# A vision tower layer: rounding of the rotary angles moved between two engines

**Trace summary.** One profiled execution on the slowest core, in us unless ns is written; L12 is line 12 of the kernel. 1 busy time (PEld: TensorE's weight loads), 2 busy tenths in 40 slices (PEclk: granted clock), 3 DMA queues, 4 the chain that ended last, 5 costly groups with the idle time before them and its releaser, 6 DMA issues. The chain is left out here.

```text
span 1296.1 us, 29057 instructions
## 1 busy us (share of the span) xinstructions
PE 1170.7 (90%) x9822; PEld 1005.7 (78%) x9823; DVE 797.0 (61%) x1515; ACT 697.0 (54%) x1288; POOL 492.2 (38%) x531
## 2 busy tenths in 40 slices
PE   2698888898888899888768999999999999999998
PEld 1477777787777777777657899899999999999997
DVE  6578888887888888877837764333333333333332
ACT  2566655666655666655515775444444444444443
POOL 0323434323433333333300775144444444444421
PEclk9888888998888998888958999999999999999999
DMA  5111122221022222011212653123333333332325
GB/s 169 41 58 40 36 74 74 75 73 53 23 70 73 73 73 73 14 60 50 65 45 71 211 190 122 50 41 49 49 49 49 49 49 49 49 49 49 57 42 163
DMA packets 61987, 88.97 MB, mean 69 GB/s; under 512 B 8882, under 2 KB 52578, under 8 KB 61874
## 3 DMA queue, kind: packets, MB, share of 16 engines
q1 hardware_dynamic: 44290, 65.64, 15.8%
q0 software_dynamic: 17072, 20.61, 10.0%
q10 hardware_dynamic: 576, 2.09, 0.5%
HBM read 56.41 MB, written 26.88 MB: 64 GB/s over the span
## 5 line engine op out<-in xcount | busy, mean ns | idle before, releaser
L323 PE MATMUL bank<-scratch,ffn_lo 128*128 128x256 f16 x1008 | 277.6, 275 | 0.0
L1370 ACT ACTIVATE scratch<-bank 128x512 f32<-128x512 f32 x220 | 130.8, 595 | 260.2 <-PE bank L323 245.4
L1416 DVE SCALAR_TENSOR_TENSOR scratch<-scratch 128x512 f16<-128x512 f32 x220 | 152.4, 696 | 171.0 <-ACT scratch L1375 171.0
L321 PE MATMUL bank<-scratch,ffn_hi 128*128 128x256 f16 x880 | 241.3, 274 | 7.0 <-DVE scratch L1409 7.0
L321 PE MATMUL bank<-ffn_hi,scratch 128*128 (+1 forms) x880 | 239.9, 273 | 1.8 <-DVE scratch L1424 1.8
L322 PE MATMUL bank<-scratch,ffn_hi 128*128 128x256 f16 x880 | 241.3, 274 | 0.0
L323 PE MATMUL bank<-ffn_hi,scratch 128*128 (+1 forms) x880 | 239.9, 273 | 0.0
L322 PE MATMUL bank<-ffn_lo,scratch 128*128 (+1 forms) x880 | 239.9, 273 | 0.0
L1337 POOL DMA_INDIRECT h_sum<-scratch x78 | 125.7, 1611 | 206.8 <-DVE scratch L1431 194.9
L321 PE MATMUL bank<-scratch 128*128 128x256 f16 (+3 forms) x512 | 153.6, 311 | 27.1 <-PEq L178 24.1
L322 PE MATMUL bank<-scratch 128*128 128x256 f16 (+3 forms) x512 | 154.1, 309 | 0.0
(11 more groups left out here) (216 smaller groups left out, 2575.3 us busy)
## 6 DMA issues: line engine op xcount, KB each, us to landing
scratch<-in_x SPq DMA_DIRECT2D x16, 768.0 KB, 5.9
scratch<-in_w_ffn SPq DMA_DIRECT2D x16, 640.0 KB
ffn_lo<-in_w_ffn SPq DMA_DIRECT2D x16, 512.0 KB, 5.0
h_sum<-ffn_lo SPq DMA_DIRECT2D x16, 256.0 KB, 4.2
x_rows<-ffn_lo SPq DMA_DIRECT2D x16, 256.0 KB, 4.4
scratch<-x_rows SPq DMA_DIRECT2D x16, 256.0 KB
scratch<-h_sum SPq DMA_DIRECT2D x16, 256.0 KB, 2.9
ffn_hi<-scratch SPq DMA_DIRECT2D x8, 448.0 KB, 6.3
```

The lines of the kernel that those rows point to most:

```text
L321: pe.matmul(out, a[0], b[0], start=start, stop=False, skip_group_check=True)
L323: return pe.matmul(out, a[1], b[0], start=False, stop=stop, skip_group_check=True)
L1370: A(hs[n % 2], H[n][:, :], ACT.Silu, scale=inv1).then_inc(s_silu, 1)
L1416: STT(hT[r][1][:, c, :], hs[n % 2].rearrange("p (c t) -> p c t", c=2), S_FH, hT[r][0][:, c, :], ALU.mult, ALU.subtract).then_inc(s_hl, 1)
```

**Starting point.**

| | value |
|---|---|
| time, median of 3 runs | 1299.04 us |
| profiled execution: its own time, its span | 1298.11 us, 1296.1 us |
| busy from 75 to 600 us (525 us of the mixer): TensorE, VectorE, ScalarE, GpSimd | 470.9, 438.6, 322.2, 184.7 us |
| granted TensorE clock from 75 to 600 us | 0.90 of full speed |
| one L788 on VectorE (128x1024 float32) at 406.92 us | 1.23 us |
| the two L782 on VectorE (128x1024 float32) at 401.33 and 403.04 us | 1.78, 2.06 us |

**Computes.**

```
h = tok(x)                                  # grey, Scharr edges: 16 images of 256 x 256
h = h + attn(layernorm(h), ...)             # a recurrent mixer along each image's 256 rows
h = h + ffn(layernorm(h), ...)              # shared expert and the best 2 of 8 experts
# inside attn, per image:
theta = cumsum(tanh(angles)[:, :, None, :] * dt[..., None] * pi, axis=1)
rc, rs = cos(theta), sin(theta)             # rotate the first 32 channels of B and C, by head
```

**Modification.** ScalarE gets a piece th, placed in its program between w and z1: it copies the two banks into "turn" with MAGIC * S_Q added, one instruction a bank. VectorE's piece th loses its two rounding instructions; its two others now compute (turn - MAGIC * S_Q) - angle, the fraction with its sign reversed. The sine is taken with a negative scale. The waits on s_bt, s_ct and s_th go to ScalarE.

```diff
+            def th(b, p):
+                wait(act, s_bt, b)
+                wait(act, s_ct, b)
+                act.wait_ge(s_th, b + 1)
+                t3 = m["turn"].rearrange("p (n t) -> p n t", n=2)
+                for i, bk in ((0, R0), (1, R1)):
+                    A(t3[:, i], bk[:, :], ACT.Copy, bias=MAGIC * S_Q).then_inc(s_rnd, 1)
+
             def sin(b, p):
                 act.wait_ge(s_fr, b + 1)
-                A(m["turn"], m["turn"], ACT.Sin, scale=TWO_PI / S_Q).then_inc(s_sin, 1)
+                A(m["turn"], m["turn"], ACT.Sin, scale=-TWO_PI / S_Q).then_inc(s_sin, 1)
...
             def th(b, p):
                 t3 = m["turn"].rearrange("p (n t) -> p n t", n=2)
-                wait(dve, s_bt, b)
-                wait(dve, s_ct, b)
-                nw(s_th, b)
-
-                for i, bk in ((0, R0), (1, R1)):
-                    TS(t3[:, i], bk[:, :], MAGIC * S_Q, -MAGIC * S_Q, ALU.add, ALU.add).then_inc(s_rnd, 1)
                 for i, bk in ((0, R0), (1, R1)):
                     dve.wait_ge(s_rnd, 2 * b + i + 1)
-                    last = TT(t3[:, i], bk[:, :], t3[:, i], ALU.subtract)
+                    last = STT(t3[:, i], t3[:, i], -MAGIC * S_Q, bk[:, :], ALU.add, ALU.subtract)
                 last.then_inc(s_fr, 1)
```

More of the change, by code:

```diff
@@ L583, in _ @@
             program(act, dict(grey=grey, split=split, conv=conv, h0=h0, uT=uT, w=w, pa=pa, pb=pb, pc=pc, px=px, cg=cg, z0=z(0),
-                              z1=z(1), sin=sin, t1=t1, t3=t3,
+                              z1=z(1), th=th, sin=sin, t1=t1, t3=t3,
                               **{f"k{j}": pair(j) for j in range(4)}))
```

**Forecast.** TensorE, nearly always busy in the mixer, pauses once a step for VectorE's serial chain to the normalised rows. Gaining 0.15 to 0.3 us a step, 2.5 to 5 us, experts unchanged, gave 1295.2 us, range 1291.5 to 1299.3.

**Effect.** New time over old: 0.9933, so faster.

The changed kernel takes 1290.16 us (median of four runs, 1289.0 to 1291.6) against 1299.37 us of the kernel before beside it (1298.2 to 1299.8): a ratio of 0.9933, 95% interval 0.992 to 0.9947, 9.2 us faster. The profiled execution has a span of 1288.0 us where the kernel before had 1296.1.

The account below looks back on a forecast made before the run.

Parts of the forecast that it names:

- Most of the removed work doesn't count: Mixer chain: of 1.28 us off VectorE, 20 us over 16 images, only the sine's wait, 4.4 us in 14 steps, can be won.
- The two new copies on ScalarE delay nothing: ScalarE's idle time before the gating silu: two copies of about 0.55 us end near 398.25, delaying nothing or a few hundredths.
- The sine gains at most 0.3 us a step: ScalarE's sine, after silu and two copies: gains only its 0.31 us wait for the fraction, at most 5 us over 16.
- A part is lost against GpSimd: Rotation after the sine: starting sooner, more falls into GpSimd's products and may lose part; 0.15 to 0.3 us a step kept.

**Why the prediction was wrong.**

**The main cause of the outcome.** The change takes 1.28 us a step off VectorE, but what makes the kernel 9.2 us faster is that the sine, and so VectorE's rotation of B and C, starts up to 0.41 us earlier in each step of the mixer, and by that comes ahead of GpSimd's product of the earlier rows in half of the steps. With the sine alone put back to its old time, by an idle copy on ScalarE, and VectorE's lighter rounding kept, the kernel took 1296.6 us against 1298.6 of before. A semaphore wait on GpSimd for the sine holds VectorE's rotation ahead of that product in every step; with it in both, an early sine gives 1284.9 us and a late one 1296.4. With 0.6 us a step of idle work given back to VectorE it is 1286.8, which against the kernel before timed beside it is the same ratio (0.9897, and 0.9899 without the load).

**Most of the removed work doesn't count: right.** The prediction said that of 20 us of VectorE time only the wait of the sine for the fraction can be won, since ScalarE has its silu and two copies to do first. That wait, 4.4 us over 14 steps, is gone from the profile, and the load put back with the order held cost nothing that shows (apart from one odd step of each, a step takes 37.47 us with and without it).

**The two new copies on ScalarE delay nothing: right.** They start 1.90 us after VectorE's weight split, which comes once a step, and ScalarE's silu 3.12 us after it, as before (3.12).

**The sine gains at most 0.3 us a step: the size was off.** It was taken from idle time alone, 0.31 us a step. Measured it is 0.41 (4.98 to 4.57 after the split) in nine of twelve steps, and 0.29 in two. The next instruction of ScalarE doesn't wait for the recorded end of the one before it: the two copies ahead of the sine start at 317.85 us, last 1.08, thus end at 318.93, and the sine starts at 318.81. As a ceiling for the whole step the 0.3 us fails with the next two points: a step in which VectorE came ahead of GpSimd took 37.49 us in place of 38.55, 1.07 less.

**A part is lost against GpSimd: this step failed.** The prediction let the rotation lose up to half of its earlier start, as more of it would fall into GpSimd's products and run slower there. The two don't slow each other by the length of their overlap; they take turns by the instruction, and who is first decides. With GpSimd first, as in all twelve steps of before, the moments, VectorE's next work, start 4.03 us after GpSimd started, whenever the rotation did. With VectorE first they start 3.13 us after the rotation: by the trace it waits for one instruction of GpSimd and not for two. Before, the rotation started at 6.07 us and GpSimd's product between 5.19 and 5.98, so VectorE always lost by 0.1 to 0.9 us; 0.4 us earlier it was first in six of twelve steps, and there the moments start at 8.79 to 8.92 us where the mean had been 9.55. In the five steps in which GpSimd was still first they start at 9.46 in the mean: the early sine alone wins almost nothing there. The six steps hold 6.4 of the 6.6 us that the twelve gained. Forcing this order in the kernel before by the wait on GpSimd, with nothing of the angles changed, shortened the rotation from 3.48 in the mean to 3.13 us in every step (1296.2 us against 1298.6, an interval of the ratio of 0.997 to 1.0001; its twelve steps took 4.8 us less, and 3.1 were lost again behind them); forcing it in the changed kernel gave 1284.9 us.

The Trainium skill, "SBUF — State Buffer", in its section "SBUF: two separate sides", says that a VectorE instruction with two SBUF inputs and a GpSimd instruction that reads SBUF hold a shared pair of ports as "an exclusive lock, not a bandwidth split", by the whole instruction. By that rule the trace agrees: one VectorE product takes 1.23 us with nobody ahead of it, and the second, behind one GpSimd instruction, 2.06; the two of GpSimd took 2.04 us where no rotation ran beside them, and 4.10 where VectorE was first.

**A term was missing: the clock.** The shorter chain also shortens TensorE's pause before the transposes, from 3.18 to 2.63 us in the mean. Around the pause's end or up to 2.4 us later the granted clock falls to 1.2 GHz for 6.8 us, in some steps for 10.2: four of twelve steps before, one after. The way from the normalised rows to the next weight split, in which nothing was changed, takes 25.5 us with the long stretch and 24.7 with the other, and went from 24.95 to 24.79 in the mean. That is 2.0 of the 6.6 us that the twelve steps gained. In the 96 steps of eight profiles the long stretch came in the 15 in which the clock fell before TensorE had started again, and in none of the 81 others; none of the 39 pauses up to 2.65 us had lasted until the clock fell, 15 of the 57 of 2.81 us or more had. That the shorter pause is the reason stands on this count; no run held the pause and changed something else.

**The sum.** Forecast was 0.15 to 0.3 us a step, 2.5 to 5 us in 16 steps. Measured is 0.55 us a step: 0.38 ahead of the normalised rows and 0.16 behind them. The 0.38 is a mean of 0.77 in the six steps in which the order turned and 0.13 in the five in which it did not, less 0.71 in the one whose sine came late. The direction was right and the amount, 3.8 us, less than half of the 9.2 that came.

**What to carry to other kernels.**

Where VectorE and GpSimd both work on operands in SBUF, look in the trace at which of their instructions starts first, step by step, and not at how long they overlap: a few tenths of a microsecond on a start can turn the order, and a semaphore wait can hold the better order. Find the path by putting the removed work back as load and by putting the one start back alone. When a chain ends in a pause of TensorE, count what the pause does to the granted clock as a term of its own, and look whether the clock falls before the pause ends.

**What the runs showed of the hardware.**

- Two products of VectorE (128x1024) and two of GpSimd (128x512) alternate: GpSimd first, 3.03 us for its two and 4.03 us from its start to VectorE's next work; VectorE first, 3.13 us for its two and up to 4.10 us for GpSimd's. In a step of the changed kernel with the load, in which they didn't meet, the moments started 2.28 us after the rotation.
- Pauses of TensorE of 2.3 to 2.65 us, in an otherwise busy stretch, were followed by the 1.2 GHz level for 6.8 us in 38 of 39 steps, and for 3.4 us in the other. After pauses of 2.8 to 3.6 us it lasted 10.2 us in the 15 of 57 steps in which the clock had fallen before the pause ended, and 6.8 in the others.
- The recorded end of a ScalarE instruction lay 0.12 us behind the start of the next (318.93 against 318.81 us).
- Ten runs of the changed kernel with the load scattered over 9.8 us (1287.0 to 1296.8); with the order held, four runs of it lay within 1.5 us. That the order is the reason isn't shown: the kernel before, with GpSimd first in all twelve steps of its profile, scattered over 11.0 us in 25 runs beside the first and over 3.8 in 13 beside the second.
